# Second Fourier layer: two convolutions, skip and residual from four passes over the image to one software pipeline

## What was changed

The four passes and the three norms between them become one function, `transforms`, without a hardware loop: 49 slots (32 chunks and a lag of 17), in each of which the first convolution of chunk c, the gelu input of chunk c - 5, the second convolution of chunk c - 6, the skip of chunk c - 12 and the residual of chunk c - 17 are worked on. Every four slots an "event" turns the moments of the last four slots into scales for all three norms: one matmul for the averages, VectorE arithmetic for the inverse root (a shift and three Newton steps instead of ScalarE's square root), and small products on GpSimd. Each of the two convolutions has a slot's share of the same PSUM banks: two for the columns, one for the modes, one for the rows. The matmuls are cut: columns by batch (8 of 64 rows and 68 columns for 4 of 128 rows and 136 columns), inverse rows into 16 of 64 columns for 8 of 128, and the output into 4 of 256 columns for one of 512; the two mode matmuls stay. Moments of the convolutions are taken from PSUM by VectorE, and ScalarE copies the results to `X`. Gelu stays in SBUF. `x1` is added to the normed image by a DMA that accumulates, issued by GpSimd.

```diff
-def convolve(nc, m, t, s, table, first):
...
-def second_skip(nc, m, t, s):
...
-def second_residual(nc, m, t, s):
...
+    c["fw_b"] = np.concatenate([fw[b, :, :, :, b].reshape(W, -1) for b in range(B)], 0)
+    c["iw_b"] = np.tile(iw[:, :, 0, 0].reshape(C, W), (2, 1))
...
+LAG_PREPARE, LAG_SECOND, LAG_SKIP, LAG_FINAL = 5, 6, 12, 17
+SLOTS = NCH + LAG_FINAL
+KINDS = 3
+def first_of(c):
+    return c + max(0, min(c, NCH) - LAG_SECOND)
+def second_of(c):
+    return c + min(c + LAG_SECOND + 1, NCH)
+def transforms(nc, m, t, s):
+    a = Arena(t.q_region)
+    u_sb = a.take(2, B, ROWS, 2 * NU)
+    scaled = a.take(2, B, ROWS, NS)
+    z_sb, pre, w = a.take(2, CH), a.take(2, CH), a.take(4, CH)
...
+    u_banks, z_bank, mode_bank = m.ps[0:2], m.ps[2], m.ps[3][:, 0:B * ROWS * NS]
+    avg_bank = u_banks[0][:, 320:320 + 2 * NI]
+    outs = [m.banks[:, 4 + 2 * par:6 + 2 * par, 0:2 * N] for par in range(2)]
...
+    def event_of(slot):
+        return slot // 4 if slot % 4 == 0 and 4 <= slot <= NCH + 12 else 0
+    def group(event, kind):
+        start = 4 * event - (4, 11, 16)[kind]
+        low, high = max(start, 0), min(start + 4, NCH)
+        at = (kind * 4 + low - start) * ROWS
+        return (low, high - low, slice(at, at + (high - low) * ROWS)) if low < high else None
     with nc.Block() as block:
+        @block.tensor
+        def _(pe):
+            def columns(c, par):
+                item = second_of(c) if par else first_of(c)
+                if par:
+                    pe.wait_ge(s.g, c + 1)
+                if item:
+                    pe.wait_ge(s.u_sb, 2 * item)
+                if not par and event_of(c - 1):
+                    pe.wait_ge(s.ev_read, event_of(c - 1))
+                source = by_image(g[:, c % 8]) if par else by_image(chunk(m.Y, c))
+                for r in range(ROWS):
+                    for b in range(B):
+                        half = slice(b * W, (b + 1) * W)
+                        mm = pe.matmul(u_banks[b][:, r * 2 * NU:(r + 1) * 2 * NU], source[half, r, :], k["fw_b"][half, :],
+                                       start=True, stop=True)
+                mm.then_inc(s.u, 1)
+            def modes(c, par):
+                item = second_of(c) if par else first_of(c)
+                pe.wait_ge(s.u_sb, 2 * item + 2)
+                if item:
+                    pe.wait_ge(s.scaled, item)
+                u = u_sb[:, par].rearrange("p b r (i s) -> p i (b r) s", i=2)
+                for i, part in enumerate("ri"):
+                    mm = pe.matmul(mode_bank, k["fin_" + part][:, :], u[:, i, :, 0:NS], start=(i == 0), stop=(i == 1))
+                mm.then_inc(s.modes, 1)
+            def rows(c, par):
+                item = second_of(c) if par else first_of(c)
+                pe.wait_ge(s.scaled, item + 1)
+                if item:
+                    pe.wait_ge(s.z_sb, item)
+                for b in range(B):
+                    for q in range(2):
+                        at = slice((2 * b + q) * H, (2 * b + q + 1) * H)
+                        for pair in range(2):
+                            for part in range(2):
+                                rows_of = slice((2 * pair + part) * 32, (2 * pair + part + 1) * 32)
+                                mm = pe.matmul(z_bank[rows_of, at], scaled[:, par, b, 2 * pair + q, 1 - part:NS - part],
+                                               k["ih"][:, part * H:(part + 1) * H], start=True, stop=True)
+                mm.then_inc(s.z, 1)
+            def outputs(c, par):
+                item = second_of(c) if par else first_of(c)
+                pe.wait_ge(s.z_sb, item + 1)
+                pe.wait_ge(s.b_done if par else s.a_done, c)
+                for q in range(2):
+                    for pair in range(2):
+                        b, half = (q + pair) % 2, slice(pair * W, (pair + 1) * W)
+                        mm = pe.matmul(m.ps[4 + 2 * par + pair][b * W:(b + 1) * W, 0:2 * N], k["iw_b"][half, :],
+                                       z_sb[half, par, b * 2 * N:(b + 1) * 2 * N], start=True, stop=True)
+                mm.then_inc(s.b_out if par else s.a_out, 1)
+            columns(0, 0)
+            modes(0, 0)
+            for c in range(SLOTS):
+                second = c - LAG_SECOND
+                if has(second):
+                    columns(second, 1)
+                if has(c):
+                    rows(c, 0)
+                if event_of(c):
+                    pe.wait_ge(s.u_sb, 2 * (second_of(second) + 1 if has(second) else first_of(c) + 1 if has(c) else 2 * NCH))
+                    pe.wait_ge(s.ev_cols, event_of(c))
+                    pe.matmul(avg_bank, k["avg64"][:, :], cols.rearrange("p a n -> p (a n)"), start=True, stop=True) \
+                      .then_inc(s.ev_avg, 1)
+                if has(second):
+                    modes(second, 1)
+                if has(c):
+                    outputs(c, 0)
+                if has(c + 1):
+                    columns(c + 1, 0)
+                if has(second):
+                    rows(second, 1)
+                if has(c + 1):
+                    modes(c + 1, 0)
+                if has(second):
+                    outputs(second, 1)
+        @block.scalar
+        def _(act):
+            act.preload_act_table_set(GELU)
+            def take_columns(c, par):
+                item = second_of(c) if par else first_of(c)
+                act.wait_ge(s.u, item + 1)
+                for b in range(B):
+                    act.copy(u_sb[:, par, b].rearrange("p r u -> p (r u)"), u_banks[b][:, 0:ROWS * 2 * NU]).then_inc(s.u_sb, 1)
+            def take_rows(c, par):
+                item = second_of(c) if par else first_of(c)
+                act.wait_ge(s.z, item + 1)
+                act.copy(z_sb[:, par], z_bank[:, :]).then_inc(s.z_sb, 1)
+            def weigh(c):
+                act.wait_ge(s.coef, (c + 16) // 4)
+                if c >= 4:
+                    act.wait_ge(s.f_done, c - 3)
+                for r in range(ROWS):
+                    at = c * ROWS + r
+                    ins = act.activation(w[:, c % 4, r * N:(r + 1) * N], m.X[:, at * N:(at + 1) * N], ACT.Identity,
+                                         scale=al[:, at:at + 1], bias=bt[:, at:at + 1])
+                ins.then_inc(s.f_w, 1)
+            def gelu(c):
+                act.wait_ge(s.pre, c + 1)
+                if c >= 8:
+                    act.wait_ge(s.t_sum, c - 7)
+                for r in range(ROWS):
+                    at = c * ROWS + r
+                    ins = act.activation(g[:, c % 8, r * N:(r + 1) * N], pre[:, c % 2, r * N:(r + 1) * N], ACT.Gelu,
+                                         scale=a3[:, at:at + 1], bias=be[:, at:at + 1])
+                ins.then_inc(s.g, 1)
+            take_columns(0, 0)
+            for c in range(SLOTS):
+                second = c - LAG_SECOND
+                if has(second):
+                    take_columns(second, 1)
+                if has(c):
+                    take_rows(c, 0)
+                if has(c - LAG_FINAL):
+                    weigh(c - LAG_FINAL)
+                if has(second - 1):
+                    act.wait_ge(s.b_bn, second)
+                    act.copy(by_pair(chunk(m.X, second - 1)), outs[1]).then_inc(s.b_done, 1)
+                if has(c + 1):
+                    take_columns(c + 1, 0)
+                if has(second):
+                    take_rows(second, 1)
+                if has(c - LAG_PREPARE):
+                    gelu(c - LAG_PREPARE)
+                if has(c):
+                    act.wait_ge(s.a_bn, c + 1)
+                    act.copy(by_pair(chunk(m.X, c)), outs[0]).then_inc(s.a_done, 1)
+        @block.gpsimd
+        def _(pool):
+            step = Chain(s.pool_step)
+            def residual(c):
+                pool.wait_ge(s.f_w, c + 1)
+                pool.dma_start(w[:, c % 4], m.x1[:, c * CH:(c + 1) * CH], accum_op=ALU.add).then_inc(m.sem_added[c % 4], 16)
+            def coefficients(event):
+                pool.wait_ge(s.ev_root, event)
+                both = slice(0, 2 * 4 * ROWS)
+                step(pool, pool.tensor_tensor(root[:, both], raised[:, both], y[:, both], ALU.mult))
+                first, second, third = (group(event, kind) for kind in range(KINDS))
+                if first:
+                    c, n, at = first
+                    wide = [P, n * ROWS]
+                    step(pool, pool.tensor_tensor(images(a3, c, n), images(t.a2, c, n), y[:, at], ALU.mult))
+                    step(pool, pool.tensor_tensor(shift[:, at], avg[:, 0, at], images(a3, c, n), ALU.mult))
+                    step(pool, pool.tensor_tensor(images(be, c, n), images(t.sb, c, n), shift[:, at], ALU.subtract))
+                    step(pool, pool.tensor_tensor(images(p1, c, n), root[:, at], col[:, 8:9].to_broadcast(wide), ALU.mult))
+                if second:
+                    c, n, at = second
+                    wide = [P, n * ROWS]
```

(233 more changed lines are left out.)

54 lines of the change are left out of this document (removed).

## The computation

```python
def _spectral_conv(x, w2, oh, ow):
    w = w2[..., 0] + 1j * w2[..., 1]
    X = jnp.fft.rfft2(x, norm='forward')
    Xk = jnp.concatenate([X[:, :, :mh, :mw], X[:, :, -mh:, :mw]], axis=2)
    Yk = jnp.einsum('bixy,ioxy->boxy', Xk, w)
    ...                                   # Yk is put back into an empty spectrum `out`
    return jnp.fft.irfft2(out, s=(oh, ow), norm='forward')

def _fno_layer(x, conv_w, skip_w, oh, ow, inner_norm=False, act=False):
    skip = jnp.einsum('bixy,oi->boxy', x, skip_w)
    xf = _spectral_conv(x, conv_w, oh, ow)
    if inner_norm:
        xf = _inorm(xf)                   # mean and variance of one 64 x 64 image
    y = xf + skip
    if act:
        y = jax.nn.gelu(y, approximate=False)
    return y
```

## Baseline

| | before |
|---|---|
| median of 3 runs | 2380.98 us (2378.34 to 2383.61) |
| profiled execution | 2379.5 us, its span 2377.7 us |
| PE (TensorE) busy | 1851.4 us, 78% |
| VectorE (DVE) busy | 1671.5 us, 70% |
| ScalarE (ACT) busy | 1558.8 us, 66% |
| GpSimd (POOL) busy | 595.9 us, 25% |
| mean granted TensorE clock | 0.913 of full speed |

### Its profile

How to read it: one execution, slowest core, us unless ns; L and a number is a source line. 1 busy time by engine, 2 the same in 40 slices (tenths; PEclk the granted TensorE clock), 3 DMA queues, 4 the chain that set the end, 5 groups by cost and what they waited for, 6 DMA issues and landing times. The chain is left out here.

```text
span 2377.7 us, 51544 instructions
## 1 busy us (share of the span) xinstructions
PE 1851.4 (78%) x14100; PEld 1386.1 (58%) x14100; DVE 1671.5 (70%) x4126; ACT 1558.8 (66%) x3843; POOL 595.9 (25%) x653
## 2 busy tenths in 40 slices
PE   3999638677778999999979699000878887689898
PEld 2666427677766999999557477000346633246643
DVE  5777787799966888887445477776568388357446
ACT  2777413377778888887757487764766564576776
POOL 1555241155520000000600000033246421136411
PEclk9999869799999999999989799555999999799999
DMA  4000100300000000000000011432212133222057
GB/s 160 1 0 0 55 0 0 142 1 0 0 1 0 1 0 0 0 0 1 0 1 0 14 66 62 128 97 64 111 75 84 49 124 124 82 88 89 30 181 243
DMA packets 65010, 123.37 MB, mean 52 GB/s; under 512 B 10673, under 2 KB 13745, under 8 KB 63281
## 3 DMA queue, kind: packets, MB, share of 16 engines
q1 hardware_dynamic: 60624, 121.51, 14.7%
q10 hardware_dynamic: 4320, 1.09, 0.2%
HBM read 63.85 MB, written 58.72 MB: 52 GB/s over the span
## 5 line engine op out<-in xcount | busy, mean ns | idle before, releaser
L1369 PE MATMUL bank<-l_pt,X 128*128 128x128 f32 x2176 | 265.7, 275 | 0.0
L1303 DVE SCALAR_TENSOR_TENSOR X<-X 128x256 f32<-128x256 f32 x544 | 227.2, 479 | 45.8 <-ACT X L1332 45.7
L1369 PEld LDWEIGHTS bank<-l_pt,X 128*128 128x128 f32 x2176 | 254.3, 192 | 0.0
L1332 ACT ACTIVATE X<-X 128x256 f32 (+1 forms) x544 | 231.9, 500 | 3.3 <-PEq L1184 3.3
L1482 ACT ACTIVATE l_q<-X,l_pt 128x128 f32 (+1 forms) x384 | 157.2, 482 | 31.9 <-POOL l_q L1736 20.6
L1119 PE MATMUL bank<-X,l_q 128*128 128x128 f32 x1280 | 158.3, 280 | 12.6 <-DVE l_q L1040 10.5
L1119 PEld LDWEIGHTS bank<-X,l_q 128*128 128x128 f32 x1280 | 149.7, 194 | 15.4 <-DVE l_q L1040 10.8
L1411 POOL TENSOR_TENSOR Y<-Y,X 128x512 f32 x32 | 39.9, 1267 | 465.3 <-ACT X L1446 465.3
L1040 DVE SCALAR_TENSOR_TENSOR l_q<-X,l_q 128x256 f32<-128x256 f32 x288 | 148.1, 576 | 3.3 <-ACT l_q L1145 3.3
L2115 PE MATMUL bank<-l_ws_parts,l_pj_high 64*128 64x256 f32 x1024 | 126.7, 307 | 29.6 <-POOL l_pj_low L2100 13.3
L1358 PE MATMUL bank<-c_eye,X 128*128 128x128 f32 x1088 | 142.9, 275 | 5.6 <-DVE X L1303 5.6
(11 more groups left out here) (307 smaller groups left out, 5101.8 us busy)
## 6 DMA issues: line engine op xcount, KB each, us to landing
chunks_kept<-l_nz_x SPq DMA_DIRECT2D x64, 256.0 KB, 2.0
gates_kept<-l_pj_g SPq DMA_DIRECT2D x64, 256.0 KB, 2.0
l_ot_x<-chunks_kept SPq DMA_DIRECT2D x64, 256.0 KB, 3.4
l_ot_g<-gates_kept SPq DMA_DIRECT2D x64, 256.0 KB, 3.8
X<-in_x SPq DMA_DIRECT2D x4, 2048.0 KB, 14.4
x_kept<-Y SPq DMA_DIRECT2D x8, 1024.0 KB, 10.6
chunks_kept<-l_q SPq DMA_DIRECT2D x32, 256.0 KB, 2.0
l_q<-chunks_kept SPq DMA_DIRECT2D x32, 256.0 KB, 2.6
```

What stands on the lines that cost most here:

```text
L1303: last = dve.scalar_tensor_tensor(out=values[:, g % 2, n, :], in0=t.xs_flat[:, ds(2 * p + 1, 1), :].rearrange("p a n -> p (a n)"), scalar= ...
L1332: ins = act.activation(values[:, g % 2, n, :], t.xs_flat[:, ds(2 * p, 1), :].rearrange("p a n -> p (a n)"), ACT.Identity, scale=t.v[:, ds( ...
L1369: mm = pe.matmul(m.ps[4 + 2 * par + b][:, 0:N], v_sb[:, g % 2, b, n * P:(n + 1) * P], t.pt[:, b, 4 * g + n, :], start=(g == 0 and n == 0), ...
```

## Timing with the edit

Change in run time: -0.42%.

| | before | after |
|---|---|---|
| median of 18 runs each, side by side | 2383.69 us (2378.34 to 2387.59) | 2372.65 us (2364.74 to 2381.65) |
| ratio, 95% interval | | 0.9958 (0.9948 to 0.9969) |
| profiled execution, its span | 2379.5 us, 2377.7 us | 2381.65 us, 2379.8 us |
| VectorE busy in the part | 293.8 us of 434.6 | 278.9 us of 435.3 |
| ScalarE busy in the part | 299.7 us | 212.9 us |

The kernel is 11 us faster by the medians, 0.42% by the ratio.

A forecast was written before the change was run, and what follows sets the result against it. VectorE was taken to bound the part: 320 us of work, 33 for the first six slots, 18 for averages and 20 for the drain make 391 us against 433. The kernel was expected at 2343 us, between 2285 and 2410.

The forecast's parts named there:

- The accumulating DMA has some four buffers of slack and should stay off the path: DMA adding `x1` to the normed image: about four buffers of slack, so no time was put down for it.
- PE, busy most of each slot, should keep most of its clock: TensorE across the pipelined slots: busy most of each, it would keep most of its clock; no size given.
- the busiest engine of a slot, which I take to be VectorE: Passes laid beside the convolutions: VectorE would set the sum, at 10.0 us per chunk, 320 us for 32 chunks.
- waits for averages: VectorE at the events: twelve waits for the averages, 18 us together.
- idle in the first slots, in which one convolution runs alone: First six slots, one convolution alone, each step waiting for the one before: 33 us.
- the drain and the other waits: End of the pipeline: 20 us for the drain; the accumulating DMA was expected to stay off the path.
- The busy term: VectorE's work in the part: 8.8 us per chunk plus 1.2 us of event steps, 320 us for 32 chunks.
- The rival by which each of the twice as many matmuls keeps its 130 ns: TensorE in both convolutions: 7.8 us per chunk instead of 3.9, 499 us, kernel about 2460 us; slower had chance 0.22.
- the 4.7 forecast: VectorE at one event: about 21 small dependent steps at 0.226 us, 4.7 us, or 1.2 us per chunk.

## Looking back

### Why the prediction was wrong

The direction was right: passes that stood one after the other were laid side by side, and the kernel became faster. The size was not: about 40 us were forecast, 11 us were measured (2383.69 to 2372.65 us).

**The main cause.** The gain stayed small since VectorE waited for the accumulating DMA of `x1`, 50.8 us in the part, of which 35.5 us stand in seven waits of 4.3 to 6.2 us at the events. The DMA was late because of GpSimd's program order: at an event GpSimd first waits for VectorE's inverse root, does the products for the scales, and only then issues a DMA whose data ScalarE had ready, at the first of the seven, almost 10 us before. With those two swapped and nothing else changed, the kernel took 2347.09 us instead of 2372.65, which is 25.6 of the 30 us that were missing to the forecast of 2343. With VectorE's last step a slot later, so that the latency of the plain slots is hidden too, it took 2338.87 us.

**The step that failed first:** "The accumulating DMA has some four buffers of slack and should stay off the path". The four buffers give slack to the engine that fills them, ScalarE, which could run ahead. The engine that empties them, VectorE, uses the data in the same slot in which the DMA is issued, and ahead of the issue stood a wait of the issuing engine, GpSimd, for VectorE itself. The slack had to be counted from the issue to the use on the engines' programs, and there it was under one slot. The Trainium skill, in "DMA: Bandwidth & Descriptors", section "SWDGE vs HWDGE vs iDMA", states that an accumulating DMA has to be issued from GpSimd; the trace agrees as far as it goes, with all 32 issued there (8.39 MB on the software queue), 0.87 us each. That is what puts the DMA behind whatever else GpSimd has in its program.

**The second step that failed:** "PE, busy most of each slot, should keep most of its clock" (PE is TensorE). It did so in the middle (0.84 to 0.94 by stretches of four slots and more), but not at the two ends, where one convolution runs alone and each of its steps waits for another engine: 0.60 in the first six slots, 0.54 in six slots near the end, where the kernel before ran both convolutions at 1.00. At the low level (1.2 GHz in place of 2.4) a chunk's inverse rows took 1.9 us and not 1.08. With matmuls of constants added in the gaps of the first slots the clock was 1.00, the six slots took 36.6 us and not 50.1, and the kernel 2360.41 us, 12.2 us less. The Trainium skill, in "TensorE: Matmul & The Clock Gate", Part 1, says that the gate goes by how busy the array has been of late; this pair of runs agrees: only TensorE was given more work, and VectorE's work there was the same 13.2 us. What the low clock costs at the other end stays open, as no run fills TensorE's gaps there.

**The third step that failed:** "the busiest engine of a slot, which I take to be VectorE". Over the part TensorE was busy 299.5 us and VectorE 278.9. In the eleven slots in which both convolutions run and no residual yet (1266.6 to 1367.0 us, with 2.7 us of the next slot), TensorE was busy 90.8 of 100.4 us and VectorE 63.2, and VectorE stood idle for 33 us beside the waits for averages, a term that the forecast put at nothing. A slot without an event took 8.1 us there whether VectorE worked 3.7 or 5.6 us of it, and 8.1 us again with 7.2 us of VectorE's work, once all three edits (the DMA issued ahead of the products, VectorE's last step a slot later, the added matmuls) had taken away the wait for the DMA. TensorE was busy 7.5 us in each. That TensorE sets these slots is read from the rows; no run makes its work shorter. The kernel before already had both prices: 3.9 us of TensorE for one convolution of a chunk, 7.8 for the two of a slot, and a scaled sum at the 347 ns per instruction of this row (1.14 us for four), at which a chunk's work on VectorE without the events comes to about 7.6 us and not 8.8:

```profile
L1522 DVE SCALAR_TENSOR_TENSOR l_q<-Y,l_pt,l_q 128x128 f32<-128x128 f32 x128 | 36.5, 347 | 26.8 <-ACT l_q L1482 26.8
```

**The sum.** By the terms of the forecast and the profiled execution, which is 9 us above the median of its kernel:

| VectorE in the part | forecast | trace |
|---|---|---|
| busy | 320 us | 278.9 us |
| idle in the first slots, in which one convolution runs alone | 33 us | 42 us (1211.0 to 1266.6) |
| idle in the next eleven slots beside the waits for averages, TensorE busy 90% | 0 | 33 us (1266.6 to 1367.0) |
| waits for averages | 18 us | 6.5 us (and 1.7 in the first slots) |
| waits for the accumulating DMA | 0 | 50.8 us |
| the drain and the other waits | 20 us | 24 us (the rest) |
| sum | 391 us | 435.3 us |

The busy term was 41 us too high, mainly since it took the scaled sums at the 1.55 us that they cost in the residual pass of the kernel before, beside GpSimd's additions; in the pipeline they took 1.13, which is 40 us less for 96 of them. The idle terms were 85 us too low, 51 of them for the DMA and 33 for the slots that TensorE sets. The two errors partly cancel, so even a forecast near the truth would have been luck and would not have shown that the terms were right.

**What held.** The rival by which each of the twice as many matmuls keeps its 130 ns fell (its own terms, 2381 less 433 plus 499 us, come to 2447 us and not the 2460 that was put down for it): 32 records of the inverse rows came in 1.08 us, 34 ns each, and two convolutions, each of one chunk, fit into a slot without an event of 8.1 us as long as no residual is in it. An event's small steps took VectorE 5.1 us (1.1 for the squares, 0.3 for the averages, 3.7 for the roots), near the 4.7 forecast, though there were eleven events and not the eight that 1.2 us per chunk comes to. Laying the passes side by side does pay: with the three edits together the kernel took 2322.62 us, 61 us under the kernel before (ratio 0.9739, 0.9721 to 0.9758).

### What to carry to other kernels

When a transfer is issued by an engine that also computes, read that engine's program in order and ask what each issue stands behind: a wait there delays the transfer even when its data and buffers are ready. Slack is the distance from issue to use in the slowest slot, not the number of buffers. When passes are fused into one pipeline, add up a slot for every engine, at prices from rows in which no other engine holds the step up. Price its fill and drain by the chain of one item, at the TensorE clock that such a chain is granted, and not by the rate of the loop before.

### What the runs showed of the hardware that was not expected

- The accumulating DMA of 256 KB from HBM took 4.2 us from the start of its issue to landing (4.0 to 5.5), of which 0.87 us are the issue on GpSimd; the plain load of `l_q` from `chunks_kept` of the same size in the kernel before, issued by SyncE, took 2.6 us.
- In the residual pass of the kernel before, only the first of the four instructions of a scaled sum was long: 0.76 to 1.17 us where the others took some 340 ns. In all 31 chunks in which a GpSimd addition was running when it started, it ended 0.14 to 0.16 us after that addition did (for one, 1572.91 to 1573.67 us beside an addition from 1572.26 to 1573.53). In the one chunk without an addition beside it, all four took their usual time. The statistic beside the same additions stayed at 0.69 us. So the 1.55 us for four are one long instruction and three plain ones. In the pipeline, where GpSimd does only small products, the instructions of a chunk's last sum take 331 to 354 ns. No run takes GpSimd's addition away alone, so the cause is read from these times.
- An event's stall reaches past itself: behind a 5.00 us wait of VectorE for the DMA the weight loads of the next slot's inverse rows took 1.48 us, their length at the low clock, and not 0.81, and the four slots that begin with this event had a mean clock of 0.84. With the DMA issued ahead of the products the same four slots had 0.91.
